# Two cross attentions of a decoder: values and ones in one product, x updated in place

**Trace summary.** The page is one execution under the profiler, slowest core; times in us unless marked ns, Lnnn a source line. Parts: engine busy times, 40 slices in busy tenths (PEclk is TensorE's granted clock), DMA queues, the critical chain, the costliest instruction groups (busy, mean ns, idle before and its releaser), DMA issues. The chain is left out here.

```text
span 2998.1 us, 69399 instructions
## 1 busy us (share of the span) xinstructions
PE 2388.9 (80%) x22092; PEld 1498.9 (50%) x22092; DVE 2145.7 (72%) x6209; ACT 1117.4 (37%) x2520; POOL 1056.4 (35%) x1552
## 2 busy tenths in 40 slices
PE   3455538999999990899978888579999999638886
PEld 2333324555555550799966656434444444425453
DVE  5999986777777766466659999667777777515345
ACT  1222213555555541222223333145555555313222
POOL 3444442222222213466644444322222222043522
PEclk8666768999999995899999999779999999669998
DMA  3000014444444421100000000244444444022344
GB/s 98 0 0 0 0 49 89 90 85 85 85 89 83 82 49 60 79 0 0 0 1 0 0 0 0 84 95 93 92 92 92 92 92 91 1 85 78 104 135 156
DMA packets 257879, 180.49 MB, mean 60 GB/s; under 512 B 34816, under 2 KB 252064, under 8 KB 257024
## 3 DMA queue, kind: packets, MB, share of 16 engines
q1 hardware_dynamic: 246176, 156.28, 23.5%
q0 software_dynamic: 7456, 18.92, 1.8%
q10 hardware_dynamic: 4160, 4.19, 0.5%
HBM read 94.21 MB, written 83.51 MB: 59 GB/s over the span
## 5 line engine op out<-in xcount | busy, mean ns | idle before, releaser
L743 ACT ACTIVATE xattn_pr<-ps 128x384 f32<-128x384 f32 (+1 forms) x1024 | 536.6, 543 | 506.4 <-PE ps L513 234.7
L617 DVE TENSOR_REDUCE xattn_mx<-ps 128x2 f32<-128x512 f32 x512 | 341.8, 678 | 140.2 <-PE ps L479 131.9
L492 PE MATMUL ps<-xattn_qp,xattn_kp 128*128 128x192 bf16 (+1 forms) x2048 | 416.0, 264 | 4.1 <-DMA xattn_qp<-xattn_mrow 3.8
L479 PE MATMUL ps<-xattn_kp,xattn_qp 96*128 96x192 bf16 (+1 forms) x2048 | 372.6, 264 | 46.1 <-DMA xattn_kp<-xattn_rows 40.3
L613 DVE CUSTOM_DVE_ANT_0 xattn_masked<-ps,xattn_band 128x192 bf16<-128x192 f32 x1024 | 323.7, 353 | 108.0 <-DVE xattn_mx L613 47.0
L492 PEld LDWEIGHTS ps<-xattn_qp,xattn_kp 128*128 128x128 bf16 x2048 | 163.8, 98 | 284.5 <-ACT xattn_pr L743 144.8
L513 PE MATMUL ps<-xattn_pr,xattn_vs 128*32 128x256 f32 (+1 forms) x4096 | 303.6, 368 | 0.0
L513 PE MATMUL ps<-xattn_pr,xattn_ones 128*32 128x256 f32 (+1 forms) x4096 | 303.6, 368 | 0.0
L479 PEld LDWEIGHTS ps<-xattn_kp,xattn_qp 96*128 96x128 bf16 x2048 | 188.9, 99 | 83.1 <-DVE xattn_mx L617 25.5
L2488 POOL TENSOR_TENSOR attn_kmask<-attn_k,const_sb 128x1024 f32<-128x1024 f32 x64 | 154.0, 2425 | 190.0 <-ACT attn_k L2365 190.0
L495 PE MATMUL ps<-xattn_band,xattn_ident 128*128 128x192 bf16 x1024 | 211.8, 247 | 0.0
(11 more groups left out here) (312 smaller groups left out, 4736.5 us busy)
## 6 DMA issues: line engine op xcount, KB each, us to landing
xattn_rows<-xattn_parts SPq DMA_DIRECT2D x128, 192.0 KB, 2.1
xattn_qp<-xattn_rows SPq DMA_DIRECT2D x256, 96.0 KB, 3.4
xattn_kp<-xattn_rows SPq DMA_DIRECT2D x256, 96.0 KB, 3.9
xattn_rows<-xattn_parts SPq DMA_DIRECT2D x128, 128.0 KB, 2.1
moe_rows_in<-region_zero SPq DMA_DIRECT2D x6, 1677.0 KB, 7.4
moe_xb<-moe_rows_in SPq DMA_DIRECT2D x78, 129.0 KB
xattn_rows<-xattn_parts SPq DMA_DIRECT2D x128, 64.0 KB, 1.8
moe_row<-moe_rows_out SPq DMA_DIRECT2D x16, 512.0 KB, 8.3
```

What stands on the lines that cost most here:

```text
L479: mm = nc.tensor.matmul(ps[:, BANK_S + j % RING, mt * D:mt * D + width], qp[u][s][0:R_MAX, h, mt * P:(mt + 1) * P], kp[u][s][0:R_MAX, h, l ...
L492: mm = nc.tensor.matmul(out, kp[u][s][:, h, nt * P:(nt + 1) * P], qp[u][s][:, h, lo:lo + width], start=True, stop=not banded)
L617: ins = nc.vector.tensor_reduce(mx[s][:, h * NT:(h + 1) * NT], ps[:, BANK_S + j % RING, :].rearrange("p (m n) -> p m n", m=NT), AX.X, ALU.max)
L743: nc.scalar.activation(out, src, ACT.Exp, scale=HD ** -0.5).then_inc(exped, 1)
```

**Timings so far.**

- time, median of three runs: 2979.65 us (2979.57 to 2985.86)
- the profiled execution's own time: 2999.95 us
- its span: 2998.1 us
- TensorE busy: 2388.9 us (80%)
- VectorE busy: 2145.7 us (72%)
- ScalarE busy: 1117.4 us (37%)
- GpSimd busy: 1056.4 us (35%)
- instructions fetched, queues q8 and q14: 0.75 MB and 0.34 MB

**Computes.**

```python
# layer 0, banded; n = sequence, t = feature, d = 8, H = 8
qkv = x @ w_in.T + b_in
q, k, v = jnp.split(qkv, 3, axis=-1)
scores = jnp.einsum('bqhd,bkhd->bhqk', q, k) / jnp.sqrt(jnp.asarray(d, q.dtype))
band = jnp.abs(idx[:, None] - idx[None, :]) <= local_size
scores = jnp.where(band[None, None], scores, neg)
attn = jax.nn.softmax(scores, axis=-1)
o = jnp.einsum('bhqk,bkhd->bqhd', attn, v).reshape(n, t, e)
o = o @ w_out.T + b_out
...
y = jax.nn.relu(o) * encodings
out = jnp.einsum('nit,io->not', y, w_ct) + b_ct[None, :, None]
```

**Modification.** Values of a head and a block of ones lie side by side in the weights of one product, so that eight output rows carry the head's outputs and eight its sums. Four heads' groups of 32 rows share one PSUM bank in two halves of 256 columns. A single ScalarE copy takes the bank to SBUF, and four products with 0/1 matrices from the constants bring outputs and sums to x's rows in a new bank, from which VectorE reads. The bank of ones alone and the products with it go. In all stages x is updated in place, without a second buffer and a copy, and mean and deviation are written straight to their table. All loops over pairs are written out in full, in every stage. Value products come at every second head.

```diff
 def over(eng, n, step):
-    step(0, 0, True, False)
-    step(1, 1, False, False)
-    with eng.Fori(2, n - 3, 2) as i:
-        step(i, 0, False, False)
-        step(i + 1, 1, False, False)
-    step(n - 2, 0, False, False)
-    step(n - 1, 1, False, True)
+    for p in range(n):
+        step(p, p % 2, p == 0, p == n - 1)
...
-        nc.vector.bn_stats(self.bst[:], self.xnew[u][:]).then_inc(self.made, 1)
+        nc.vector.bn_stats(self.bst[:], self.core.x[:, p, :]).then_inc(self.made, 1)
         v.wait_ge(self.made, nth(p, 3, 2))
-        nc.vector.tensor_scalar(self.core.x[:, p, :], self.xnew[u][:], 1.0, None, ALU.mult)
-        nc.vector.bn_aggr(self.agg[:], self.bst[:]).then_inc(self.made, 1)
+        nc.vector.bn_aggr(self.core.stat[:, p, :], self.bst[:]).then_inc(self.made, 1)
...
-    def keep(self, nc, v, p):
-        v.wait_ge(self.rstd, nth(p, 2, 2))
-        nc.vector.tensor_scalar(self.core.stat[:, p, 0:1], self.agg[:, 0:1], 1.0, None, ALU.mult)
-        nc.vector.tensor_scalar(self.core.stat[:, p, 1:2], self.rs[:, 1:2], 1.0, None, ALU.mult)
...
-                    if part < 2:
-                        wait(pe, o_kept, nth(p - 1, 2, part + 1))
-                    first = t == 0 and nt == 0
+                        wait(pe, o_kept, p)
+                    first = t % 2 == 0 and nt == 0
...
-                        w32 = ones[:, t, :] if sums else vs[u][:, QUAD * g + t, nt, :]
-                        mm = nc.tensor.matmul(ps[g * COLS:(g + 1) * COLS, BANK_O + sums, q], w32,
-                                              pr[(QUAD * t + g) % (2 * QUAD)][:, nt, q],
-                                              start=first, stop=(t == QUADS - 1 and nt == NT - 1), tile_position=(0, g * COLS))
+                        out = ps[g * COLS:(g + 1) * COLS, BANK_O, t // 2 * D + q.start:t // 2 * D + q.stop]
+                        mm = nc.tensor.matmul(out, vs[u][:, QUAD * g + t, nt, :], pr[(QUAD * t + g) % (2 * QUAD)][:, nt, q],
+                                              start=first, stop=(t % 2 == 1 and nt == NT - 1), tile_position=(0, g * COLS))
+                def align(p):
+                    pe.wait_ge(o_kept, p + 1)
+                    wait(pe, normal, nth(p - 1, 3, 3))
+                    for sums in range(2):
+                        for half in range(2):
+                            at = C_SELECT + (2 * sums + half) * P
+                            mm = nc.tensor.matmul(ps[:, BANK_N, sums * D:(sums + 1) * D], c[:, at:at + P], o_sb[:, half, :],
+                                                  start=(half == 0), stop=(half == 1))
+                    mm.then_inc(aligned, 1)
...
-                        if j >= QUAD - 1:
-                            multiply(p, u, j - (QUAD - 1))
-                        elif not first:
-                            multiply(p - 1, 1 - u, NHS + j - (QUAD - 1))
+                        if j % 2 == 1 and j > 1:
+                            multiply(p, u, (j - 3) // 2)
+                        elif j == 1 and not first:
+                            multiply(p - 1, 1 - u, TURNS - 1)
+                        if j == 4 and not first:
+                            align(p - 1)
...
-                    nc.vector.reciprocal(rden[:, x], o_sb[:, 1, x]).then_inc(normal, 1)
+                    nc.vector.reciprocal(rden[:, x], ps[:, BANK_N, D + half * P:D + (half + 1) * P]).then_inc(normal, 1)
...
-                    nc.vector.tensor_tensor(on[:], o_sb[:, 0, :], rden[:], ALU.mult).then_inc(normal, 1)
+                    nc.vector.tensor_tensor(on[:], ps[:, BANK_N, 0:D], rden[:], ALU.mult).then_inc(normal, 1)
...
-                    nc.scalar.activation(o_sb[:, sums, :], ps[:, BANK_O + sums, 0:D], ACT.Copy).then_inc(o_kept, 1)
+                    nc.scalar.activation(o_sb[:].rearrange("p a b -> p (a b)"), ps[:, BANK_O, :], ACT.Copy).then_inc(o_kept, 1)
```

More of the change, by code:

```diff
@@ L63 @@
 C_TOKEN = C_SPARE + BLOCKS
-C_ALL = C_TOKEN + 2 * (PAIRS // PARTS_R)
+C_SELECT = C_TOKEN + 2 * (PAIRS // PARTS_R)
+C_ALL = C_SELECT + 4 * P
 def constant_table():
@@ L84, in constant_table @@
     c[:, C_ONES:C_ONES + P] = 1.0
+    for to in range(P):
+        head, d = divmod(to, 8)
+        g, b, a = head // 4, head // 2 % 2, head % 2
+        c[32 * g + 16 * a + d, C_SELECT + b * P + to] = 1.0
+        c[32 * g + 16 * a + 8 + d, C_SELECT + (2 + b) * P + to] = 1.0
     c[:, C_UPTO:C_UPTO + E8 * E8] = (j <= i).astype(np.float32)[None, :]
@@ L180, in __init__, with statistics @@
         self.core = core
-        self.xnew = [core.sb(f"{name}_xnew{u}", [P, D], ctx=ctx) for u in range(2)]
         self.bst = core.sb(f"{name}_bst", [P, 6], ctx=ctx)
-        self.agg = core.sb(f"{name}_agg", [P, 2], ctx=ctx)
-        self.rs = core.sb(f"{name}_rs", [P, 2], ctx=ctx)
+        self.rs = core.sb(f"{name}_rs", [P, 1], ctx=ctx)
         self.made = core.sem(f"{name}_made")
         self.rstd = core.sem(f"{name}_rstd")
-    def statistics(self, nc, v, p, u):
+    def statistics(self, nc, v, p):
         v.wait_ge(self.made, nth(p, 3, 1))
-        nc.vector.bn_stats(self.bst[:], self.xnew[u][:]).then_inc(self.made, 1)
+        nc.vector.bn_stats(self.bst[:], self.core.x[:, p, :]).then_inc(self.made, 1)
         v.wait_ge(self.made, nth(p, 3, 2))
-        nc.vector.tensor_scalar(self.core.x[:, p, :], self.xnew[u][:], 1.0, None, ALU.mult)
-        nc.vector.bn_aggr(self.agg[:], self.bst[:]).then_inc(self.made, 1)
+        nc.vector.bn_aggr(self.core.stat[:, p, :], self.bst[:]).then_inc(self.made, 1)
     def reciprocal_std(self, nc, g, p):
         g.wait_ge(self.made, nth(p, 3, 3))
-        nc.gpsimd.tensor_tensor(self.rs[:, 0:1], self.agg[:, 1:2], self.core.eps, ALU.add).then_inc(self.rstd, 1)
+        wait(g, self.rstd, nth(p, 2, 0))
+        nc.gpsimd.tensor_tensor(self.rs[:], self.core.stat[:, p, 1:2], self.core.eps, ALU.add).then_inc(self.rstd, 1)
         g.wait_ge(self.rstd, nth(p, 2, 1))
-        nc.gpsimd.tensor_tensor(self.rs[:, 1:2], self.rs[:, 0:1], self.core.mhalf, ALU.pow).then_inc(self.rstd, 1)
-    def keep(self, nc, v, p):
-        v.wait_ge(self.rstd, nth(p, 2, 2))
-        nc.vector.tensor_scalar(self.core.stat[:, p, 0:1], self.agg[:, 0:1], 1.0, None, ALU.mult)
-        nc.vector.tensor_scalar(self.core.stat[:, p, 1:2], self.rs[:, 1:2], 1.0, None, ALU.mult)
+        nc.gpsimd.tensor_tensor(self.core.stat[:, p, 1:2], self.rs[:], self.core.mhalf, ALU.pow).then_inc(self.rstd, 1)
 def begin_loads(core, name, loads):
@@ L328, in wide_attention @@
     COLS = P // QUAD
-    BANK_S, BANK_T, BANK_O, BANK_PREP, BANK_END = 0, 2, 4, 6, 7
+    BANK_S, BANK_T, BANK_O, BANK_N, BANK_PREP, BANK_END = 0, 2, 4, 5, 6, 7
+    TURNS = 2 * QUADS
     Q_ROWS = ((0, 3), (1, 2), (2, 1))
@@ L360, in wide_attention @@
         vs = [sb(f"vs{u}", [P, NHS, NT, COLS]) for u in range(2)]
-        ones = sb("ones", [P, QUAD, COLS])
         pr = [sb(f"pr{r}", [P, NT, D]) for r in range(2 * QUAD)]
@@ L380, in wide_attention @@
         scores, maxed, max_parts, max_turned, max_kept = (sem(n) for n in ("scores", "maxed", "max_parts", "max_turned", "max_kept"))
-        scores_t, exped, multiplied, o_kept, normal = (sem(n) for n in ("scores_t", "exped", "multiplied", "o_kept", "normal"))
+        scores_t, exped, multiplied, o_kept, aligned, normal = (sem(n) for n in ("scores_t", "exped", "multiplied", "o_kept", "aligned", "normal"))
         gated_mm, gated, out_mm = (sem(n) for n in ("gated_mm", "gated", "out_mm"))
@@ L498, in multiply @@
                 def multiply(p, u, part):
-                    t, (nt, sums) = part // QUAD, divmod(part % QUAD, 2)
-                    if part % QUAD == 0:
+                    t, nt = divmod(part, NT)
+                    if nt == 0:
                         pe.wait_ge(exped, idx(p, QUAD * (t + 1)))
@@ L572, in step @@
                             project(p + 2, u)
-                        if banded and not first and j == 7:
+                        if banded and not first and j == 10:
                             gate_product(p - 1)
@@ L576, in step @@
                             make_values(p + 1, 1 - u)
-                        if banded and not first and j == 10:
+                        if banded and not first and j == 13:
                             out_product(p - 1)
@@ L592, in _ @@
                 over(pe, PAIRS, step)
-                for j in range(QUAD - 1):
-                    multiply(PAIRS - 1, 1, NHS + j - (QUAD - 1))
+                multiply(PAIRS - 1, 1, TURNS - 1)
+                align(PAIRS - 1)
                 if banded:
@@ L629, in reciprocal_sums @@
                 def reciprocal_sums(p, half):
-                    v.wait_ge(o_kept, nth(p, 2, 2))
+                    v.wait_ge(aligned, p + 1)
                     wait(v, normal, nth(p - 1, 3, 3))
                     x = slice(half * P, (half + 1) * P)
-                    nc.vector.reciprocal(rden[:, x], o_sb[:, 1, x]).then_inc(normal, 1)
```

(68 more changed lines are left out.)

4 lines of the change are left out of this document (removed).

**Outcome.** Run time stayed within half a per cent, down by 0.23%.

The changed kernel takes 2975.55 us (median of 20 runs, 2967.02 to 2987.44) against 2983.2 us before (20 runs), ratio 0.9977, 95% interval 0.9967 to 0.9986: 8 us faster; 2858 us were forecast. The profiled execution has a span of 2971.5 us, against 2998.1 us before; the latter execution took 2999.95 us by its own time, 17 us more than the median.

A forecast was written before the change was run, and what follows sets the result against it. The prediction took TensorE to bound both cross attentions: 2979.65 us, less 147 saved there, plus 35 given back, less 10 gained elsewhere, about 2858 us, between 2805 and 2905.

The forecast's parts named there:

- The first half: Both cross attentions: TensorE's work falls by 1.6 us a pair in the first, 3.0 in the second, 147 us in all.
- about 35 are given back: Cross attentions: products at every second head, four selecting ones together, two score banks and busy VectorE return about 35 of 147 us.
- its way to slower: Unrolled loops: every engine waits for instructions, 2.5 us in each of 64 cross-attention pairs, 160 us, about 3015 us; slower 0.05.
- Some 10 us elsewhere: Outside the cross attentions: VectorE loses x's copy and two small copies per pair; with loops unrolled, some 10 us gained.

**Why the prediction was wrong.**

The prediction took TensorE as the only limit of the two cross attentions and took from their time what the change takes from TensorE, 147 us, less 35 us of waits and with 10 us gained elsewhere. The first half was right: TensorE's work fell by 2.0 and 3.1 us a pair, about 164 us in all, measured in kernels whose score operands were placed only once (1.6 and 3.0 were forecast).

The step that failed is "about 35 are given back". All of it was, and 22 us more: the cross attentions grew from 688.3 to 694.8 us and from 640.7 to 656.0. Those 35 us are 0.55 us a pair; TensorE's idle time rose from 0.1 to 2.5 us a pair in the first attention and from 0.5 to 3.5 us in the second. The main cause is that TensorE, 97 to 99% busy, stood level with other limits that its own load hid, and none of them was shortened; the idle time that came of it also lowered TensorE's clock.

- VectorE, GpSimd and ScalarE. The score banks let TensorE run two heads ahead of VectorE. The four selecting products take 1.89 us in one slot (a slot is one head's share of a pair). VectorE then has its reciprocals, values and output products at once, while TensorE waits for a free bank and for GpSimd's split of the maxima ahead of their turn (TensorE's transposition of them). VectorE's own waits for scores rose from 89.5 to 130.1 us between 2050 and 2500 us. With the operand placement taken out of the kernels with and without the change, TensorE was busy all the time before and idled 2.3 and 2.1 us a pair after, and the cross attentions differed by 29 us, not 164. With the placement in, and the four products with VectorE's work behind them spread over the pair, the changed kernel took 2921.56 us, 54 us less.
- The placement of operands. First score of a pair, maxima of eight heads, their turn, maxima rows, placement of the operands of the pair after next, first score of the next pair: a round through SyncE's queue and memory. In the second attention 7.6 us of it lay behind the turn before and 7.7 us after, and TensorE already waited 0.5 us in each pair for it before. Taking the placement out gave 88 us in the changed kernel and 31.5 us in the kernel before, so it took some 56 us of the change's gain.
- TensorE's clock, which the prediction took as full. Before, every pair between 600 and 1080 us and between 2020 and 2530 us was granted 1.00 of full speed (2.4 GHz). After, behind some of the waits of 1.6 to 2.7 us for the placement, the clock fell to the lower level (1.2 GHz) for a part of a pair. From turn to turn, in the first attention 17 of 23 pairs kept 1.00 and took 20.05 us (before 20.21); the other 6, at 0.91, took 22.19. In the second 14 of 25 kept 1.00 and took 18.84 us (before 18.85); the other 11, at 0.91, took 20.07. So the growth stands in the pairs whose clock fell, though these tend to hold the longer waits as well. TensorE's busy time was 0.40 and 0.60 us a pair above that of the full-clock pairs, by which the clock cost, as an estimate, some 32 us over 64 pairs.
- The loops. Written out in full in the kernel before and nothing else changed, they made it 0.43% slower (interval 0.25% to 0.61%), with 22 us of growth in the cross attentions. The prediction had this as its way to slower, with 160 us; it measured 17. What it cost in the changed kernel, where TensorE has room, was not measured.

Two pairs of the first attention after, one with a fall of the clock and one without (stretch, length; busy us of TensorE, its weight loads, VectorE, ScalarE, GpSimd; granted clock, DMA share, GB/s):

```profile
663.56:685.99 22.43, 18.98 (x183) 13.16 (x183) 14.88 (x93) 10.54 (x23) 4.75 (x12) 0.92 0.36 79
729.43:749.55 20.12, 17.65 (x182) 12.20 (x183) 15.01 (x93) 10.54 (x23) 4.79 (x12) 1.00 0.47 89
```

These shares overlap and are not to be summed. That the lump and VectorE's work behind it cost was shown in the kernel as it is (54 us) and, without the placement, in the second attention (17.18 to 16.38 us a pair). In the first attention without the placement, spreading shortened the pairs at full clock from 19.92 to 19.31 us and moved the wait to another turn, behind which the clock fell in 17 of 23 pairs. Why that attention gains nothing from the change once the placement is out (676.9 us before, 678.6 after) is open: VectorE's order or the path through VectorE and GpSimd itself.

"Some 10 us elsewhere" was too small: the causal attention fell from 412.9 to 382.3 us. Unrolling alone gave 4 of these 31 us. The rest came, it seems, with x and the table written in place, for VectorE is the busiest engine there (309.5 of 340 us, 1550 to 1890 us) and lost a copy of 1406 ns and two of 147 and 144 ns per pair; that part was not run alone. Lines of VectorE, 1550 to 1890 us before:

```profile
L192 DVE TENSOR_SCALAR x_now<-attn_xnew 128x256 f32 x27 | 38.0, 1406 | 0.9
...
L203 DVE TENSOR_SCALAR x_stat<-attn_agg 128x1 f32 x27 | 4.0, 147 | 0.0
L204 DVE TENSOR_SCALAR x_stat<-attn_rs 128x1 f32 x27 | 3.9, 144 | 0.0
```

So 8 us faster is 31 us gained where the forecast hardly looked, less what the cross attentions lost. A sign had been in the page before, in the group of plain scores (L479), idle time and what ended it:

```profile
L479 PE MATMUL ps<-xattn_kp,xattn_qp 96*128 96x192 bf16 (+1 forms) x2048 | 372.6, 264 | 46.1 <-DMA xattn_kp<-xattn_rows 40.3
```

Of these 40.3 us 20.5 are two waits at the start of the two cross attentions. In the second attention there is besides a wait in every pair, 12.0 us in 24 waits between 2050 and 2500 us: there a second limit stood within half a microsecond of a nearly full engine. In the first attention only 1.1 us fell between 700 and 1000 us, and the sign was not there.

**What to carry to other kernels.**

Before work is taken from a full engine, look for waits of that engine that are short but come in every turn: what ends them is the next limit, and its round (here scores, maxima, turn, placement) has to be timed by itself, from one turn to the next. Once the engine idles, its granted clock has to be read pair by pair as well, for here the idle time cost clock. Work that is added should not stand in one lump where two engines are coupled by two buffers, and not inside the part of a turn that a transfer waits for. A change that is made of several parts (packing, in place, unrolled loops) has several signs: here a gain in one stage hid a loss in two others.

**What the runs showed of the hardware.**

VectorE's product of outputs and reciprocals took 407 to 1324 ns before (1296 ns mean in the stretch 872.67 to 1034.10 us) with both inputs in SBUF, and 411 to 426 ns after with one of them in PSUM. In the trace before, the long one at 907.30 us lies over a GpSimd instruction:

```profile
907.30 1.28 DVE L643 TENSOR_TENSOR xattn_on<-xattn_o,xattn_rden 128x256 f32<-128x256 f32 x1
```

```profile
907.15 1.16 POOL L818 TENSOR_TENSOR xattn_parts<-xattn_rest,xattn_parts 128x512 bf16<-128x512 f32 x1 [0.79 <-ACT xattn_parts L771]
```

The Trainium skill, "GPSIMD Engine Reference", section Specifications, says that GpSimd shares its SBUF interfaces with VectorE and contends with instructions that have two SBUF inputs; by that rule the trace agrees.

The instruction queues moved 0.75 and 0.34 MB with loops and 2.95 and 0.99 MB with the same kernel unrolled, so, as far as these queues show, a loop's code was not moved anew at each turn; and the unrolled kernel was the slower one. The Trainium skill, "Runtime: NRT & Kernel Launch", section Instruction fetch mechanics, has full unrolling as preferable where possible and sequential fetch as mostly hidden; in this kernel the measurement goes the other way, by 0.43%, and no run shows that fetching is the reason.

TensorE's clock is granted at 1.00 of full speed in the stretches 872.67 to 1034.10 and 2050 to 2500 us before and at 0.99 and 0.96 after. Behind a wait of 1.66 us the same product took 1.11 us that took 0.67 us a pair later, in TensorE's timeline after:

```profile
859.88 0.34 PE L478 MATMUL ps<-xattn_kp,xattn_qp 96*128 96x192 bf16 x2 [1.66 <-DMA xattn_kp<-xattn_rows]
...
862.34 1.11 PE L528 MATMUL ps<-xattn_xn,wide_q 128*128 128x256 f32 x2
...
883.48 0.67 PE L528 MATMUL ps<-xattn_xn,wide_q 128*128 128x256 f32 x2
```

From 860 to 863 us the granted clock was 0.64. With the placement out and the selecting products spread, every pair of the first attention held the same wait of about 1.85 us; the clock fell behind it in 17 of 23 pairs, and TensorE's busy time was 19.0 us in these and 17.5 us in the 6 others. Idle time of TensorE thus cost more than itself: about 1.5 us for each fall.
